# A windowed attention block on one core: wider stationaries for three groups of products on TensorE

## The chip, the core and the metric

One Trainium2 chip, one of its cores. The metric is the device time of one launch in microseconds (us). The program runs on one core, so no other core's span enters. All data are float32, apart from the small product that subtracts the row maxima from the scores, which is in bf16.

## The reference

The input is 16 images of 64 channels and 16x16 pixels. A shifted-window transformer block is computed: a normalization over the channels, a cyclic shift by 4, four 8x8 windows an image, attention of 8 heads inside each window, an output and a second projection, the shift undone, the first residual, a second normalization, a hidden layer of 256 with gelu, and the second residual.

```python
xn = _ln2d(x, norm1_g, norm1_b)
xn = jnp.roll(xn, shift=(-SHIFT, -SHIFT), axis=(2, 3))
windows = _window_partition(xn, win)
attn_out = _mha(windows, in_w, in_b, out_w, out_b)
attn_out = attn_out @ proj_w.T + proj_b
y = _window_reverse(attn_out, win, hp, wp, b)
y = jnp.roll(y, shift=(SHIFT, SHIFT), axis=(2, 3))
y = shortcut + y
z = _ln2d(y, norm2_g, norm2_b)
z = jnp.einsum('bchw,oc->bohw', z, fc1_w) + fc1_b[None, :, None, None]
z = jax.nn.gelu(z, approximate=False)
z = jnp.einsum('bchw,oc->bohw', z, fc2_w) + fc2_b[None, :, None, None]
return y + z
```

## The kernel before, in words

The 16 images are worked off as 8 tiles of two images ("images 0 to 7" in the text below are these tiles, k in the code), each 128 partitions by 256 elements (TOK). Channel-major data have 64 channels of one image of the pair on the lower and of the other on the upper 64 partitions. Everything stays in SBUF; inputs are loaded once at the start, results are stored in four steps of two tiles.

The five engines run programs written out by hand, each a sequence of slots t = 0 to 7 with work of several tiles in a fixed order; semaphores tie them together. In a slot, TensorE's order (`slot`, lines 526 to 558) is: scores of tile t+1 and transposed scores of tile t, first half (`scores_both`, into banks ps_s and ps_t, line 319); the product that subtracts the row maxima from the transposed scores (`shift_scores`, line 387); projections of queries, keys and values of tile t+3 (`project_qk`, line 293, and `project_v`, line 305, into ps_m); the values weighed by the probabilities, second half of tile t-1 (`weigh_values`, line 405, into ps_u); the output projection of tile t-2 (`project_out`, line 421, into ps_o); the second halves of scores and shift; transposes (lines 282 and 450); the weighed values of tile t, first half; and the sums over channels of y and of y squared of tile t-2 (`y_sum`, line 433, into ps_o), from which VectorE and ScalarE make the second norm's variance. After slot 7 a written-out tail holds the hidden layer (`fc1`, line 464, and `fc2`, line 480) with the last tiles' output projections and sums between them (lines 586 to 606).

The other engines feed this. VectorE (DVE) finds the row maxima (line 640), transposes small tiles and forms the first residual. ScalarE (ACT) copies projections out of PSUM, takes the exponentials (line 912), the squares of y (line 924) and gelu. POOL spreads the maxima (line 1043), computes the reciprocal roots (lines 1028 and 1052), widens them (line 1059) and adds two of the residuals. The SP queue issues the DMAs that copy queries and keys into masked form (line 252) and the stores.

A product on TensorE can occupy a part of the 128x128 array. A position names the part: `tile_position=(C * w, C * s)` with 64 rows and 64 columns makes four parts of 64*64, `(0, 32 * j)` four parts of 128*32. The profile prints the shape as rows*columns ("64*64"). The pieces that the change touches are these, before:

- queries and keys, per tile: 4 products of 64*64 over 256 moving columns;
- output projection, per tile: 8 products of 128*32 over 128 moving columns;
- sums of y and y squared, per tile: 16 products of 128*32, where 32 tokens are the stationary and two columns of ones (one for each image of the pair) move.

The products of biases that the prediction names (lines 495 and 497, `late_products_bias`) hold 64*128 weights and move one column.

Of the kernel before, what the change touches and what calls it, by code (L numbers as in the profile page):

```python
# [13 lines left out]
B, C, HH, WW = 16, 64, 16, 16  # L14
WIN, SHIFT = 8, 4
# [4 lines left out]
P = 128  # L20
TOK = HH * WW
TILES = B // 2
L = WIN * WIN
BLK = TOK // P
# [6 lines left out]
ALL = TILES * TOK  # L31
# [17 lines left out]
def swin_block_kernel(nc, x_tok_d, x_ch_d, early_d, ident_d, late_d, out_d):  # L49
    ctx = ExitStack()  # L50
    with ctx:
        def sb(name, shape, dtype=F32):
            return ctx.enter_context(nc.sbuf_tensor(name, shape, dtype))

        def bank(name, n=1):
            return ctx.enter_context(nc.psum_tensor(name, [P, n, 512], F32))
# [5 lines left out]
        x_ch = sb("x_ch", [P, ALL])  # L62
# [7 lines left out]
        ones2 = early[:, E_ONES:E_ONES + 2]  # L70
# [13 lines left out]
        w_qkv = sb("w_qkv", [P, 3 * C])  # L84
        b_qk = sb("b_qk", [P, 1])
        b_v = sb("b_v", [P, 1])
        w_out = sb("w_out", [P, 2, C])
# [13 lines left out]
        xn = sb("xn", [P, 2, TOK])  # L101
# [10 lines left out]
        attn = sb("attn", [P, TOK])  # L112
        y_all = sb("y_all", [P, ALL])
        y_sq = sb("y_sq", [P, TOK])
# [5 lines left out]
        rstd2_x = sb("rstd2_x", [P, 2, BLK, P])  # L120
# [6 lines left out]
        ps_m = bank("ps_m", 2)  # L127
        ps_u = bank("ps_u")
        ps_o = bank("ps_o")
# [138 lines left out]
        def _(pe):  # L268
# [17 lines left out]
            def project_qk(k):  # L286
                pe.wait_ge(xn_copied, k + 1)
                if k >= 2 * AHEAD + 1:
                    pe.wait_ge(z_done, k - 2 * AHEAD)
                for w in range(2):  # L290
                    r = slice(C * w, C * w + C)
                    for s in range(2):
                        ins = nc.tensor.matmul(ps_m[C * s:C * s + C, w, 0:TOK], w_qkv[r, C * s:C * s + C],  # L293
                                               xn[r, k % 2, :], start=True, stop=True, tile_position=(C * w, C * s))
                ins.then_inc(qk_projected, 1)

            def project_v(k):
# [12 lines left out]
            def project_qkv(k):  # L310
                project_qk(k)
                project_v(k)
# [97 lines left out]
            def project_out(k):  # L410
                pe.wait_ge(attn_done, k + 1)
                if k == 0:
                    pe.wait_ge(late_weights_made, 6)
                    pe.wait_ge(w_fc1_made, 1)
                if k >= 1:
                    pe.wait_ge(y_var_done, k)
                o4 = ps_o[:, 0, 0:TOK].rearrange("q (n u i) -> q n u i", n=BLK, u=2)
                for u in range(2):
                    for j in range(4):
                        w, c = j // 2, 32 * (j % 2)  # L420
                        ins = nc.tensor.matmul(o4[32 * j:32 * j + 32, :, u, :], w_out[:, u, c:c + 32],  # L421
                                               attn[:, w * P:(w + 1) * P], start=True, stop=True, tile_position=(0, 32 * j))
                ins.then_inc(out_projected, 1)

            def y_sum(k):
                pe.wait_ge(y_done, k + 1)
                pe.wait_ge(y_squared, k + 1)
                for n in range(BLK):
                    for s in range(2):
                        for j in range(4):  # L430
                            c = n * P + 32 * j
                            src = y_sq[:, c:c + 32] if s else y_all[:, k * TOK + c:k * TOK + c + 32]
                            ins = nc.tensor.matmul(ps_o[32 * j:32 * j + 32, 0, 4 * n + 2 * s:4 * n + 2 * s + 2], src, ones2,
                                                   start=True, stop=True, tile_position=(0, 32 * j))
                ins.then_inc(y_summed, 1)

            def y_spread(k):
# [88 lines left out]
            def slot(t):  # L526
# [14 lines left out]
                if t >= 2:  # L541
                    weigh_values(t - 1, 1)
                    project_out(t - 2)
# [13 lines left out]
                if t >= 2:  # L557
# [6 lines left out]
                             start=True, stop=True).then_inc(bias_product_done, 1)  # L564
# [4 lines left out]
                             start=True, stop=True).then_inc(w_in_mean_done, 1)  # L569
            warm_up(1)  # L570
            x_transpose(0)
            warm_up(2)
            pe.wait_ge(w_qkv_made, 1)
            project_qk(0)
            late_products_out()
            warm_up(2)
# [10 lines left out]
            fc1(0, 1)  # L587
            weigh_values(TILES - 1, 1)
            project_out(TILES - 2)
            fc1(1, 0)  # L590
            y_spread(TILES - 4)
            y_spread(TILES - 3)
            y_sum(TILES - 2)
            fc1(1, 1)
            project_out(TILES - 1)
            fc1(2, 0)
            y_sum(TILES - 1)
# [417 lines left out]
        def _(pool):  # L1015
# [39 lines left out]
            def ln2_widen(k):  # L1055
                pool.wait_ge(y_rstd_done, k + 1)
                if k >= 2:
                    pool.wait_ge(y_rstd_spread, k - 1)
                nc.gpsimd.tensor_scalar(rstd2_x[:, k % 2].rearrange("q n (w c) -> q n w c", w=2),  # L1059
                                        rstd2[:].unsqueeze(3).to_broadcast([P, BLK, 2, C]), 1.0, None,  # L1060
                                        op0=ALU.mult).then_inc(y_rstd_wide, 1)

# [104 lines left out]
```

## Time and profile before

| | us |
|---|---|
| time before, median of 2 runs (91.22 and 92.32) | 91.77 |
| the profiled execution | 91.43 |
| its span, first to last instruction | 89.6 |
| matmul in flight | 80.5 |
| weight loads in flight | 49.7 |
| DVE, ACT, POOL busy | 64.3, 50.8, 47.0 |

The profiled execution's own time is 1.8 us above its span: what lies around the span is launch and end. The granted TensorE clock of the whole run is 1.00, full speed. In the profile's rows PE is the matmul and PEld the weight load, which may overlap; a start is measured, the end of a matmul is modelled, so durations of single matmuls include their way through the array, and what one costs is read from start to start. "idle ... <-X" names who released the instruction; "issue" means that the profile shows nothing that it waited for.

### The profile page before, as it was taken

The numbers are of one execution on the slowest core, as the hardware profiler recorded it, in microseconds if no ns is written. First come the engines' busy times: TensorE is split into PE (matmuls) and PEld (weight loads), VectorE is DVE, ScalarE is ACT, GpSimd is POOL, SyncE is SP. The second block draws the span as 40 slices with busy tenths as digits, with TensorE's granted clock in tenths as the row PEclk, the third lists the DMA queues.
The fourth block names the chain that finished last, engine by engine and source line by source line (L and its number), as shares of the span: only waits on it lengthen the run. The fifth ranks groups of instructions, "written<-read, shape, count | busy, mean of one in ns | idle before, by whom it ended". The sixth has DMA issues, their size and how long they took to land.

```text
span 89.6 us, 4488 instructions
## 1 busy us (share of the span) xinstructions
PE 80.5 (90%) x1890; PEld 49.7 (55%) x1890; DVE 64.3 (72%) x208; ACT 50.8 (57%) x85; POOL 47.0 (52%) x64
## 2 busy tenths in 40 slices
PE   5997999797999998999899969697999999999960
PEld 5975756544774676577567636265564544143420
DVE  4999989989899799859869849389380764333160
ACT  0494998970579297097475526066359496353500
POOL 7989829982826706952913961925906225800000
PEclk9999999999999999999999999999999999999999
DMA  1899300111111111112021111000000000031233
GB/s 35 233 374 422 128 22 6 56 60 35 44 37 44 50 40 45 44 38 64 30 64 38 51 44 51 7 0 0 7 7 0 0 7 0 0 117 33 89 123 117
DMA packets 3620, 5.75 MB, mean 64 GB/s; under 512 B 1072, under 2 KB 1840, under 8 KB 3472
## 3 DMA queue, kind: packets, MB, share of 16 engines
q1 hardware_dynamic: 2736, 3.08, 10.5%
q10 hardware_dynamic: 864, 2.38, 7.1%
q8 instruction: 15, 0.25, 1.2%
q14 instruction: 5, 0.04, 0.2%
HBM read 2.64 MB, written 1.05 MB: 41 GB/s over the span
## 4 chain that ended last, share of the span: by engine, by line
PE 45%; POOL 18%; issue 17%; DVE 16%; ACT 0%; POOLq 0%; DVEq 0%
POOL max_x L1043 6%; PE ps_s L319 6%; PE ps_u L480 5%; POOL rstd L1052 4%; POOL rstd_x L1059 4%; PE ps_s L464 4%; PE ps_u L405 3%; DVE stats L620 3%; PE ps_t L464 3%; PE ps_t L319 3%; DVE row_max L640 3%; PE ps_m L464 2%; PE ps_o L480 2%; PE ps_m L293 2%; DVE masked L813 2%
## 5 line engine op out<-in xcount | busy, mean ns | idle before, releaser
L640 DVE TENSOR_REDUCE row_max<-ps_s 128x16 f32<-128x1024 f32 x15 | 18.2, 1215 | 4.2 <-PE ps_s L319 3.9
L319 PE MATMUL ps_s<-masked,qk 32*64 32x256 f32 x240 | 17.2, 386 | 3.0 <-issue 1.6
L912 ACT ACTIVATE probs<-ps_t 128x1024 f32<-128x1024 f32 x13 | 13.3, 1025 | 11.4 <-PE ps_t L387 11.3
L1043 POOL TENSOR_TENSOR max_x<-max_t,early 128x256 bf16<-128x256 bf16 x14 | 8.7, 618 | 18.7 <-DVE max_t L653 18.7
L319 PE MATMUL ps_t<-masked,qk 32*64 32x256 f32 x224 | 15.7, 388 | 0.1
L1052 POOL TENSOR_TENSOR rstd<-y_var,minus_half 128x4 f32<-128x4 f32 x8 | 8.3, 1034 | 7.4 <-DVE y_var L699 7.3
L319 PEld LDWEIGHTS ps_s<-masked,qk 32*64 32x64 f32 x240 | 8.4, 131 | 6.4 <-issue 3.6
L405 PE MATMUL ps_u<-probs,vz 128*32 128x64 f32 x512 | 10.8, 222 | 0.1
L405 PEld LDWEIGHTS ps_u<-probs,vz 128*32 128x32 f32 x512 | 8.0, 109 | 3.4 <-issue 3.1
L659 DVE STREAM_TRANSPOSE sums<-ps_u 128x512 f32<-128x512 f32 x8 | 5.7, 708 | 4.6 <-PE ps_u L405 4.6
L1028 POOL TENSOR_TENSOR rstd<-var,minus_half 128x4 f32<-128x4 f32 x8 | 8.4, 1054 | 1.0 <-DVE var L628 0.4
L319 PEld LDWEIGHTS ps_t<-masked,qk 32*64 32x64 f32 x224 | 7.2, 131 | 1.2 <-issue 0.8
L924 ACT ACTIVATE y_sq<-y_all 128x256 f32<-128x256 f32 x8 | 3.3, 417 | 7.3 <-DVE y_all L685 4.1
L271 PE MATMUL ps_t<-zeros 128*128 128x128 f32 x32 | 6.4, 359 | 1.0 <-DVE zeros L811 1.0
L1059 POOL TENSOR_SCALAR rstd_x<-rstd 128x256 f32<-128x256 f32 x8 | 6.9, 857 | 0.7
L881 ACT ACTIVATE qk<-ps_m,b_qk 128x512 f32<-128x512 f32 x7 | 4.8, 686 | 3.0 <-PE ps_m L305 2.9
L1085 POOL MEMSET masked<- 128x2048 f32 x3 | 5.4, 1805 | 1.8 <-DVE row_max L640 1.8
L271 PEld LDWEIGHTS ps_t<-zeros 128*128 128x128 f32 x32 | 5.6, 260 | 1.1 <-DVE zeros L811 1.0
L903 ACT ACTIVATE vz<-ps_m 64x256 f32<-64x256 f32 x16 | 6.0, 372 | 0.2
L387 PE MATMUL ps_t<-max_x,minus_sel 64*64 64x256 bf16 x104 | 5.4, 281 | 0.0
L293 PE MATMUL ps_m<-xn,w_qkv 64*64 64x256 f32 x64 | 5.1, 392 | 0.2
L421 PE MATMUL ps_o<-attn,w_out 128*32 128x128 f32 x128 | 5.0, 273 | 0.0
(113 smaller groups left out, 152.7 us busy)
## 6 DMA issues: line engine op xcount, KB each, us to landing
masked<-qk SPq DMA_DIRECT2D x54, 32.0 KB, 2.1
x_ch<-x_ch_d ACTq DMA_DIRECT2D x1, 1024.0 KB, 7.5
out_d<-result SPq DMA_DIRECT2D x3, 256.0 KB, 2.6
x_tok<-x_tok_d ACTq DMA_DIRECT2D x1, 512.0 KB, 5.5
late<-late_d ACTq DMA_DIRECT2D x1, 352.0 KB, 4.6
x_tok<-x_tok_d SPq DMA_DIRECT2D x2, 128.0 KB, 3.2
x_tok<-x_tok_d ACTq DMA_DIRECT2D x1, 256.0 KB, 4.2
out_d<-result SPq DMA_DIRECT2D x2, 128.0 KB, 2.1
```

The costliest lines, as they stand in the source:

```text
L271: nc.tensor.matmul(ps[:, 0, 0:P], zeros[:], zeros[:], start=True, stop=True)
L293: ins = nc.tensor.matmul(ps_m[C * s:C * s + C, w, 0:TOK], w_qkv[r, C * s:C * s + C], xn[r, k % 2, :], start=True, stop=True, tile_position ...
L319: return nc.tensor.matmul(ps[o:o + L, g, n * TOK:(n + 1) * TOK], qk[r:r + RG, b, w, t], masked[r:r + RG, b, :, w, t], start=(n == 0), stop ...
L405: ins = nc.tensor.matmul(u5[32 * h:32 * h + 32, w, n, :, g, :], vz[:, k % VB, w, n, SLOTS * g + h, :], probs[:, w, c:c + L], start=True, s ...
L464: ins = nc.tensor.matmul(fc1_bank(s, m)[:, w, :], w_fc1[r, m * P:(m + 1) * P], z_all[r, s * STEP:(s + 1) * STEP], start=True, stop=True, t ...
L480: ins = nc.tensor.matmul(fc2_bank(s, a)[C * w:C * w + C, 0, a:b], w_fc2_t[:, m * C:(m + 1) * C], hidden[:, s % 2, m, w, a:b], start=(m == ...
L640: nc.vector.tensor_reduce(row_max[:, w, 0:16], score_bank(k, w)[:].rearrange("q g (h j) -> q (g h) j", j=L), axis=AX.X, op=ALU.max).then_i ...
L912: nc.scalar.activation(probs[:, w, :], scores_t_bank(k, w)[:].rearrange("q g c -> q (g c)"), ACT.Exp).then_inc(probs_done, 1)
L1028: nc.gpsimd.tensor_tensor(rstd1[:, b, :], var1[:, b, :], minus_half[:], op=ALU.pow).then_inc(x_rstd_done, 1)
L1043: nc.gpsimd.tensor_tensor(max_x[:, k % 2, w, :].rearrange("q (c i) -> q c i", c=8), bf16_high(max_t[:, w, :]).unsqueeze(1).to_broadcast([P ...
L1052: nc.gpsimd.tensor_tensor(rstd2[:].rearrange("q n w -> q (n w)"), y_var[:].rearrange("q n w -> q (n w)"), minus_half[:], op=ALU.pow).then_ ...
L1059: nc.gpsimd.tensor_scalar(rstd2_x[:, k % 2].rearrange("q n (w c) -> q n w c", w=2), rstd2[:].unsqueeze(3).to_broadcast([P, BLK, 2, C]), 1. ...
```

## The change

Three groups of products get whole or half-width stationaries, and the layout of the channel-major tensors is changed to suit. The 128 partitions of a tile now hold 64 channels of the left and of the right column of windows in place of one image and the other, so that the 256 elements of a partition run over both images. Input `x_ch` and output are rearranged on the host; their shapes and the DMAs are as before.

- Queries and keys: one product of 64*128 for each half of the partitions, 2 in place of 4.
- Output projection: one product of 128*64 over all 256 columns for each half of the result, 2 in place of 8.
- Sums of the second norm: 128 tokens at once as a 128*128 stationary, 4 in place of 16.

The number of moving columns of the first two is the same in all (2 times 256 a row part); the waits and the other engines' programs are unchanged.

```diff
                 for w in range(2):
                     r = slice(C * w, C * w + C)
-                    for s in range(2):
-                        ins = nc.tensor.matmul(ps_m[C * s:C * s + C, w, 0:TOK], w_qkv[r, C * s:C * s + C],
-                                               xn[r, k % 2, :], start=True, stop=True, tile_position=(C * w, C * s))
+                    ins = nc.tensor.matmul(ps_m[:, w, 0:TOK], w_qkv[r, 0:2 * C], xn[r, k % 2, :],
+                                           start=True, stop=True, tile_position=(C * w, 0))
                 ins.then_inc(qk_projected, 1)
...
-                o4 = ps_o[:, 0, 0:TOK].rearrange("q (n u i) -> q n u i", n=BLK, u=2)
                 for u in range(2):
-                    for j in range(4):
-                        w, c = j // 2, 32 * (j % 2)
-                        ins = nc.tensor.matmul(o4[32 * j:32 * j + 32, :, u, :], w_out[:, u, c:c + 32],
-                                               attn[:, w * P:(w + 1) * P], start=True, stop=True, tile_position=(0, 32 * j))
+                    ins = nc.tensor.matmul(ps_o[C * u:C * u + C, 0, 0:TOK], w_out[:, u, :], attn[:],
+                                           start=True, stop=True, tile_position=(0, C * u))
                 ins.then_inc(out_projected, 1)
...
-                for n in range(BLK):
+                for w in range(BLK):
                     for s in range(2):
-                        for j in range(4):
-                            c = n * P + 32 * j
-                            src = y_sq[:, c:c + 32] if s else y_all[:, k * TOK + c:k * TOK + c + 32]
-                            ins = nc.tensor.matmul(ps_o[32 * j:32 * j + 32, 0, 4 * n + 2 * s:4 * n + 2 * s + 2], src, ones2,
-                                                   start=True, stop=True, tile_position=(0, 32 * j))
+                        src = y_sq[:, w * P:(w + 1) * P] if s else y_all[:, k * TOK + w * P:k * TOK + (w + 1) * P]
+                        ins = nc.tensor.matmul(ps_o[:, 0, 4 * w + 2 * s:4 * w + 2 * s + 2], src, ones2,
+                                               start=True, stop=True)
                 ins.then_inc(y_summed, 1)
...
-                nc.gpsimd.tensor_scalar(rstd2_x[:, k % 2].rearrange("q n (w c) -> q n w c", w=2),
+                nc.gpsimd.tensor_scalar(rstd2_x[:, k % 2].rearrange("q w (u c) -> q w u c", u=2),
                                         rstd2[:].unsqueeze(3).to_broadcast([P, BLK, 2, C]), 1.0, None,
                                         op0=ALU.mult).then_inc(y_rstd_wide, 1)
...
-    x_ch = xr.transpose(0, 2, 1, 3, 5, 4, 6).reshape(P, ALL)
+    x_ch = xr.transpose(5, 2, 1, 0, 3, 4, 6).reshape(P, ALL)
...
-    out = np.asarray(r.results[0]["out_d"]).reshape(2, C, TILES, HH // WIN, WW // WIN, WIN, WIN)
-    out = out.transpose(0, 2, 1, 3, 5, 4, 6).reshape(B, C, HH, WW)
+    out = np.asarray(r.results[0]["out_d"]).reshape(2, C, TILES, 2, HH // WIN, WIN, WIN)
+    out = out.transpose(3, 2, 1, 4, 5, 0, 6).reshape(B, C, HH, WW)
```

On TensorE the order of slot 4 in the kernel before reads as follows, from the shift of its first half to the scores of its second (ps_m takes the projections, ps_u the weighed values, ps_o the output projection; shapes are stationary columns x moving columns).

```order
L387 MATMUL ps_t<-max_x,minus_sel 64x8x32 x8
L293 MATMUL ps_m<-xn,w_qkv 64x256 x4
L305 MATMUL ps_m<-w_qkv,xn 64x64 x8
L405 MATMUL ps_u<-probs,vz 32x2x32 x16
L421 MATMUL ps_o<-attn,w_out 32x2x64 x8
L319 MATMUL ps_s<-masked,qk 64x256 x4
```

The same place after the change; the lines of the file are one to six lower.

```order
L386 MATMUL ps_t<-max_x,minus_sel 64x8x32 x8
L292 MATMUL ps_m<-xn,w_qkv 128x256 x2
L304 MATMUL ps_m<-w_qkv,xn 64x64 x8
L404 MATMUL ps_u<-probs,vz 32x2x32 x16
L417 MATMUL ps_o<-attn,w_out 64x256 x2
L318 MATMUL ps_s<-masked,qk 64x256 x4
```

Nothing changes its place; the second and the fifth row change their shape and their number. The end of the same slot on TensorE before, from the weighed values to the next slot's scores (early holds the ones):

```order
L405 MATMUL ps_u<-probs,vz 32x2x32 x16
L433 MATMUL ps_o<-early,y_all 32x2 x4
L433 MATMUL ps_o<-early,y_sq 32x2 x4
L433 MATMUL ps_o<-early,y_all 32x2 x4
L433 MATMUL ps_o<-early,y_sq 32x2 x4
L319 MATMUL ps_s<-masked,qk 64x256 x4
```

And after the change:

```order
L404 MATMUL ps_u<-probs,vz 32x2x32 x16
L427 MATMUL ps_o<-early,y_all 128x2
L427 MATMUL ps_o<-early,y_sq 128x2
L427 MATMUL ps_o<-early,y_all 128x2
L427 MATMUL ps_o<-early,y_sq 128x2
L318 MATMUL ps_s<-masked,qk 64x256 x4
```

Again the order stays, and each row of four products becomes one.

## Rows read from the trace of the kernel before

**Rows 1.** The page: busy shares, the instruction queue (packets, MB, share), the chain by engine.

```profile
PE 80.5 (90%) x1890; PEld 49.7 (55%) x1890; DVE 64.3 (72%) x208; ACT 50.8 (57%) x85; POOL 47.0 (52%) x64
...
q8 instruction: 15, 0.25, 1.2%
...
PE 45%; POOL 18%; issue 17%; DVE 16%; ACT 0%; POOLq 0%; DVEq 0%
```

**Rows 2.** Waits: waiter <- waited for: us in total, times, longest.

```profile
POOL max_x L1043 <- DVE max_t L653: 18.7, 11, 3.4
...
PE ps_s L319 <- DVE row_max L640: 0.9, 2, 0.7
...
PE ps_o L433 <- ACT y_sq L924: 0.7, 1, 0.7
```

**Rows 3.** Stretches: length, busy time (x instructions) of each engine, clock, DMA.

```profile
36.88:40.69 3.81, 3.80 (x126) 2.54 (x127) 2.64 (x7) 2.52 (x5) 2.53 (x5) 1.00 0.15 47
...
52.55:56.92 4.37, 3.40 (x126) 2.19 (x126) 2.23 (x6) 1.47 (x3) 2.36 (x4) 1.00 0.13 41
...
sum 24.02, PE 21.97 PEld 14.43 DVE 18.48 ACT 12.56 POOL 13.25; mean PE 3.66 PEld 2.40 DVE 3.08 ACT 2.09 POOL 2.21
```

**Rows 4.** Timeline of weight loads: start, length, line, count, [idle before <- releaser].

```profile
36.89 0.19 PEld L319 LDWEIGHTS ps_t<-masked,qk 32*64 32x64 f32 x5 [0.59 <-issue]
...
44.65 0.15 PEld L305 LDWEIGHTS ps_m<-w_qkv,xn 64*64 64x64 f32 x4 [0.39 <-issue]
...
48.42 0.14 PEld L405 LDWEIGHTS ps_u<-probs,vz 128*32 128x32 f32 x4 [0.24 <-issue]
...
52.55 0.14 PEld L319 LDWEIGHTS ps_s<-masked,qk 32*64 32x64 f32 x4 [1.03 <-issue]
...
56.93 0.13 PEld L319 LDWEIGHTS ps_s<-masked,qk 32*64 32x64 f32 x1 [1.27 <-issue]
```

**Rows 5.** Timeline of matmuls, slot 4: end of the shift, queries and keys, values.

```profile
43.58 0.28 PE L387 MATMUL ps_t<-max_x,minus_sel 64*64 64x256 bf16 x4
43.68 0.60 PE L293 MATMUL ps_m<-xn,w_qkv 64*64 64x256 f32 x8
44.12 0.28 PE L305 MATMUL ps_m<-w_qkv,xn 64*64 64x64 f32 x8
```

**Rows 6.** Timeline of matmuls, slot 4: last weighed values, output projection, scores.

```profile
45.34 0.24 PE L405 MATMUL ps_u<-probs,vz 128*32 128x64 f32 x4
45.39 0.62 PE L421 MATMUL ps_o<-attn,w_out 128*32 128x128 f32 x16
45.94 0.42 PE L319 MATMUL ps_s<-masked,qk 32*64 32x256 f32 x1
```

**Rows 7.** Timeline of matmuls, end of slot 3: last weighed values, sums, scores.

```profile
41.90 0.24 PE L405 MATMUL ps_u<-probs,vz 128*32 128x64 f32 x4
41.95 0.22 PE L433 MATMUL ps_o<-early,y_all 128*32 128x2 f32 x8
...
42.14 0.27 PE L433 MATMUL ps_o<-early,y_sq 128*32 128x2 f32 x8
42.39 0.43 PE L319 MATMUL ps_s<-masked,qk 32*64 32x256 f32 x2
```

**Rows 8.** Timeline of matmuls, slot 0: last values, products of biases, scores.

```profile
22.34 0.24 PE L305 MATMUL ps_m<-w_qkv,xn 64*64 64x64 f32 x4
...
22.51 0.60 PE L495 MATMUL ps_o<-early,late 64*128 64x1 f32 x4
22.97 0.36 PE L497 MATMUL ps_o<-early,late 64*128 64x1 f32 x2
23.30 0.45 PE L319 MATMUL ps_s<-masked,qk 32*64 32x256 f32 x4
```

**Rows 9.** Timeline of the wide layer: loads at its first shape, matmuls without a change.

```profile
67.29 0.30 PEld L464 LDWEIGHTS ps_s<-z_all,w_fc 64*128 64x128 f32 x4
67.83 0.19 PEld L464 LDWEIGHTS ps_t<-z_all,w_fc 64*128 64x128 f32 x2 [0.24 <-issue]
...
81.46 0.59 PE L464 MATMUL ps_s<-z_all,w_fc 64*128 64x512 f32 x2
81.89 1.02 PE L464 MATMUL ps_t<-z_all,w_fc 64*128 64x512 f32 x4
```

## The prediction, made before the run

> **What bounds the kernel now.** I read the page's shares first, then the chain, the waits, and last the timeline of TensorE. The page has a matmul in flight for 90% of the span and instruction fetches of 0.25 MB in 15 packets; the chain gives PE 45% and POOL 18% [rows 1]. A share of 90% does not yet say that TensorE sets the pace, and the chain runs through POOL in the middle, so the waits have to decide. POOL idles 18.7 us before the spread of the maxima, always for DVE, while matmuls wait 0.9 us for DVE's maxima and 0.7 us for ScalarE's squares in the whole program [rows 2]. So the others wait for TensorE. In the timeline one product follows the other from about 21 us to 86 us, and only the result's addition, its store and a few us at the start lie outside. What TensorE gains or loses there moves the end.
>
> There is one more thing in that stretch: pauses of the weight loads before which "issue" stands, 0.59, 0.39, 0.24, 1.03 and 1.27 us, 3.52 us together [rows 4]. They are no waits for data. Between the start of one block and the next (blocks cut where pauses end or would fall) the profile has some 126 matmuls and 126 loads, with a few semaphore instructions 256 instructions, and such a block takes 4.0 us in the mean and 4.37 us at most [rows 3]. The 15 fetches of the page divide TensorE's about 3,860 instructions into the same pieces of 256 (0.25 MB / 15 is 16 KB each). I read the pauses as TensorE outrunning its instruction fetch. In the six blocks no matmul was in flight for 24.02 - 21.97 = 2.05 us [rows 3]; the loads' idle time of 3.52 us is the other bound. I take the middle, 2.8 us.
>
> **The change part by part.** Every float32 product shows as two passes (four products of queries and keys are 8 matmuls), each with a load of its own. The sum is made on starts of matmuls.
>
> First, what a change of tile shape costs. Scores' shift and the projection of queries and keys have one shape, 64*64: the shift's second pass starts at 43.58, the projection at 43.68, 0.10 us for 256 bf16 columns [rows 5]. Between the output projection (128*32) and the scores (32*64), TensorE first finishes: the projection's 16 matmuls are 4 groups of 0.11 us and would end at 45.83, but the scores start at 45.94, 0.11 us later [rows 6]. Call it 0.10 us. Behind a change the first load is not hidden either: the second pass of the wide layer (64*128, 512 columns; the next loads start with it) comes 67.83 - 67.29 = 0.54 us after the first where the shape is new, and 81.89 - 81.46 = 0.43 us where it is not [rows 9], so 0.10 us for 128 columns; by proportion 0.05 us for 64 and 0.03 us for 32. These rows show several pairs of shapes, but not the step from 128*32 to 128*64 that the output projection now makes. There the trace leaves 0 to 0.15 us open and I take the 0.15 us of the other pairs.
>
> By the Trainium skill, TensorEngine Tiling, section Tiling Modes (Key Properties), going to another tiling mode drains TensorE, while going to another tile of the same mode does not. By that rule the new shapes pay a drain at each border, and a sum without it would be about 2 us lower; the gap in rows 6 agrees with the rule.
>
> Queries and keys, 4 products of 64*64 into 2 of 64*128. The same 256 columns in two passes, so nothing is gained in streaming. Before: 43.58 to 44.12, 0.54 us [rows 5]. After: 0.20 (shape) + 0.22 and 0.10 (first pass with an open load) + 0.21 and 0.10 (second pass, shape) + 0.05 (open load of the values' projection) = 0.88 us: 0.34 us more, 0.35 with the rounding of unrounded starts. That is for images 4 to 7: 1.4 us. Images 1 to 3 already come behind a change of shape (scores ahead), so 0.2 us each; image 0 has the weight products of shape 64*128 behind it and stays even. Images 1 and 2 stand where TensorE waits for DVE anyway (the 0.9 us of rows 2), so I count image 3 alone. Together 1.6 us; 2.0 us if that cover is gone.
>
> Output projection, 8 products of 128*32 over 128 columns into 2 of 128*64 over 256. Streaming is the same again: before 4 groups of 0.11 us, after 2 of 0.21 us. Before: last group of the weighed values 45.34 to scores 45.94, 0.60 us [rows 6]. After: 0.15 + 0.21 + 0.05 + 0.31 = 0.72 to 0.74 us. That is 0.14 us more for six of the eight images; the last one stands between two wide layers and changes shape on both sides today too, and image 4's is followed by the wait for the squares. 0.8 us.
>
> Sums of the second norm, 16 products of 128*32 into 4 of 128*128, all with 2 moving columns. Here the load is everything. With four column tiles the loads of four 32-column pieces run side by side: 32 passes start between 41.95 and about 42.23, and from the last weighed values to the scores it is 41.90 to 42.39, 0.49 us [rows 7]. A whole 128-column load has no partner. The nearest row is the product of biases with 128 columns held and one moving: four passes take 22.51 to 22.97, 0.115 us each, two more and the change of shape 0.33 us, and the step in is 22.34 to 22.51, 0.17 us [rows 8]. Eight such passes: 0.17 + 0.46 + 0.23 + 0.33 = 1.19 us, against 0.49: 0.70 us more, 0.69 with unrounded starts. Below, the loads could be hidden whole (0 to be added); above, nothing in the rows is slower than the first pass's 0.13 us, which adds 1 us in all. I take the row. Eight images would be 5.5 us. Some falls into waits: image 0's sums stand ahead of a wait of about 0.27 us, image 4's start late for the squares (0.7 us of rows 2), and image 6's come behind whole 128*128 transposes, without a change of shape. That takes off 0.3 us: 5.2 us.
>
> So TensorE gets 1.6 + 0.8 + 5.2 = 7.6 us more to do. Against it stand the pauses. The change takes out 640 of the 3,860 instructions (8 an image in queries and keys, 24 in the output projection, 48 in the sums). In the stretch of the six blocks 256 instructions go (two images' queries and keys, four output projections, three sums) and about 3.3 us come in (0.7 + 0.5 + 2.1): five blocks in 24.0 - 2.8 + 3.3 = 24.5 us, 4.9 us for 256 instructions, over the 4.37 us that the slowest fetch took [rows 3]. So the pauses go: -2.8 us, between -2.05 and -3.52.
>
> The net is +4.8 us. DVE, ScalarE and POOL keep their instructions; POOL's widening has another order of the same 128x256 elements, and the two layouts in memory have the same rows of the same size. What is late next is unchanged: TensorE. The profiled execution took 91.43 us (span 89.6 and 1.8 around it), 0.3 us under the median of the two runs, 91.77. 91.43 + 4.8 = 96.3 us.
>
> **The rivals.** (a) The pauses stay, because the fetch is late for another reason than the rate (the loads of the masked copies on the same queues). For it: the pauses lie in the stretch with many such copies. Against it: they lie 256 instructions apart, and a block without them exists (36.88 to 40.69, 3.81 us). Time: 91.43 + 7.6 = 99.1 us.
>
> (b) The middle goes by POOL's and DVE's chain, as the chain of waits has it, and TensorE's extra time between 34 and 62 us vanishes in slack, with the pauses. What is left is outside: output projections of images 0, 5 and 6 (0.42), queries and keys of images 3 and 4 (0.55), sums of images 5 to 7 (0.75 + 0.65 + 0.65), 3.0 us: 94.4 us. Against it speaks POOL's idle time of 18.7 us.
>
> (c) The other side: TensorE pays by instruction and not by load, and loads and changes of shape hide behind the matmuls in flight. Place: the sums, where 32 passes become 8; price: nothing added and 2.8 us of pauses gone, 88.6 us. It decides as soon as the three parts add less than 2.8 us together, that is if a 128-column load in the sums costs under 0.04 us where rows 8 have 0.115. Against it: those rows have no moving work to speak of either, and still step at the load's pace.
>
> The Trainium skill's TensorEngine Tiling, section Performance Considerations (Instruction Overhead), has a rule in this direction: each matmul carries some 60 cycles whatever its moving size, so that fewer are better. By that figure alone the 192 passes fewer in the sums would be about 4.8 us, an estimate from the page at 2.4 GHz; rows 7, with 32 passes in 0.28 us, go against it, since side by side they pass one by one in 0.01 us.
>
> **How the numbers follow.** My forecast 0.74, (a) 0.11, (b) 0.11, (c) 0.04. The likeliest is 96.3 us. Its own bounds: pauses 2.05 to 3.52 give 95.6 to 97.0; the unseen 0.15 us of the output projection's step takes off up to 0.9; first passes of 0.13 us and the covers counted above add up to 1.7. Toward (a) and (b) I go from 94.0 to 99.2 us, which leaves out (c) and the tails. 2% of 91.77 is 1.8 us, about what a measurement of this kernel tells from no change: slower means above 93.6 us. Forecast, (a) and (b) lie there but for a part of (b) and of the low tail: slower 0.89, within 2% 0.07, faster 0.04.
>
> **What would show it.** In the profile after: sums whose 8 passes step 0.11 us and take 1.1 to 1.2 us from weighed values to scores; the queries' and keys' two passes 0.32 us apart; gaps of 0.2 us ahead of both; no pauses with "issue" of more than 0.3 us before scores; 1,570 matmuls instead of 1,890, 12 or 13 fetches. I am wrong if the sums step faster than 0.08 us (then c), if POOL's wait for the maxima shrinks by what TensorE gains (then b), or if blocks of 256 instructions still end in pauses (then a).

## The result, and the profile after

The change makes the kernel slower: ratio 1.0345 to the kernel before, 95% interval 1.0291 to 1.0399. The median over all eleven runs is 99.32 us against 92.05, but in most of these runs the granted TensorE clock was below full for a part of the time, so the ratios here go by the runs within 1.5% of each kernel's fastest, and the profile is of a run at full clock. The profiled execution took 94.94 us, with a span of 93.1 us where it had been 89.6: 3.5 us more, where the prediction had 4.8.

The page of the changed kernel, with the lines that answer to [rows 1]:

```profile
span 93.1 us, 3848 instructions
...
PE 86.0 (92%) x1570; PEld 52.4 (56%) x1570; DVE 65.0 (70%) x208; ACT 51.4 (55%) x85; POOL 47.1 (51%) x64
...
q8 instruction: 12, 0.20, 0.9%
...
PE 57%; DVE 17%; issue 11%; POOL 11%; ACT 0%; POOLq 0%
```

TensorE has 640 instructions fewer (320 matmuls, 320 loads), three fetches fewer, and is busy for longer. The chain now goes through it for 57% of the span.

The waits of the changed kernel, against [rows 2]:

```profile
POOL max_x L1037 <- DVE max_t L647: 18.4, 11, 3.6
...
PE ps_o L427 <- ACT y_sq L918: 1.3, 2, 0.7
```

POOL waits for the maxima as long as before, so TensorE's extra work didn't go into POOL's slack. A wait of the sums for the squares has come up a second time (once before, [rows 2]).

Blocks of 256 instructions of the changed kernel, as [rows 3] has them before:

```profile
35.01:39.68 4.67, 4.67 (x128) 3.34 (x128) 3.34 (x7) 2.68 (x5) 4.34 (x7) 1.00 0.15 46
...
49.62:54.06 4.44, 4.44 (x137) 3.12 (x135) 3.78 (x10) 2.17 (x4) 2.51 (x3) 1.00 0.15 48
...
sum 24.35, PE 23.66 PEld 15.69 DVE 18.60 ACT 12.93 POOL 14.03; mean PE 4.73 PEld 3.14 DVE 3.72 ACT 2.59 POOL 2.81
```

Five blocks take 24.35 us, 4.9 us each, and none of the pauses of [rows 4] is left. The 0.69 us without a matmul are the new wait for squares; without them it is 4.7 us each, so that the 4.9 of the prediction is met with the help of a wait that it didn't have. Loads do stand idle for 0.39 us with "issue" ahead of some scores (at 47.66, for one), where the prediction wanted nothing above 0.3; that is the change of shape behind the output projection, and it doesn't recur every 256 instructions.

Timeline of matmuls in slot 4: shift, queries and keys, values (against [rows 5]):

```profile
45.13 0.41 PE L386 MATMUL ps_t<-max_x,minus_sel 64*64 64x256 bf16 x8
45.47 0.70 PE L292 MATMUL ps_m<-xn,w_qkv 64*128 64x256 f32 x4
46.10 0.28 PE L304 MATMUL ps_m<-w_qkv,xn 64*64 64x64 f32 x3
```

The second pass of the shift starts 0.14 us into it, at 45.27; from there to the values it is 0.83 us against 0.54 before, and the values' own open load is another 0.05. The output projection in the same slot (against [rows 6]):

```profile
46.91 0.23 PE L404 MATMUL ps_u<-probs,vz 128*32 128x64 f32 x3
47.08 0.65 PE L417 MATMUL ps_o<-attn,w_out 128*64 128x256 f32 x4
47.66 0.43 PE L318 MATMUL ps_s<-masked,qk 32*64 32x256 f32 x2
```

0.75 us against 0.60. The gap ahead of the projection is 0.17 us where it was 0.05: the step from 128*32 to 128*64, of which no row had told, behaves like the other changes of shape. The sums at the end of slot 3 (against [rows 7]):

```profile
42.92 0.24 PE L404 MATMUL ps_u<-probs,vz 128*32 128x64 f32 x4
43.09 0.38 PE L427 MATMUL ps_o<-early,y_all 128*128 128x2 f32 x2
...
43.78 0.36 PE L427 MATMUL ps_o<-early,y_sq 128*128 128x2 f32 x2
44.08 0.43 PE L318 MATMUL ps_s<-masked,qk 32*64 32x256 f32 x2
```

1.16 us against 0.49, and the last two of the eight passes start at 43.78, six passes after 43.09: 0.115 us each, the pace of [rows 8].

What came that was not forecast is in slot 5. First the kernel before, from the scores to the sums of image 3 (timeline of all engines, image 3's residual is made in two steps on ScalarE and POOL):

```profile
51.39 0.42 PE L319 MATMUL ps_s<-masked,qk 32*64 32x256 f32 x1
...
52.55 0.44 PE L319 MATMUL ps_s<-masked,qk 32*64 32x256 f32 x4 [0.73 <-issue]
...
52.92 0.73 POOL L1065 TENSOR_TENSOR y_all<-y_part,x_ch 128x256 f32<-128x256 f32 x1
...
53.60 0.41 PE L387 MATMUL ps_m<-max_x,minus_sel 64*64 64x256 bf16 x8
53.69 0.42 ACT L924 ACTIVATE y_sq<-y_all 128x256 f32<-128x256 f32 x1 [1.69 <-POOL y_all L1065]
...
54.42 0.22 PE L433 MATMUL ps_o<-early,y_all 128*32 128x2 f32 x8
```

And the same place after the change:

```profile
53.55 0.45 PE L318 MATMUL ps_s<-masked,qk 32*64 32x256 f32 x4
...
54.60 0.41 PE L386 MATMUL ps_m<-max_x,minus_sel 64*64 64x256 bf16 x8
...
54.94 0.65 PE L404 MATMUL ps_u<-probs,vz 128*32 128x64 f32 x32
54.96 0.73 POOL L1059 TENSOR_TENSOR y_all<-y_part,x_ch 128x256 f32<-128x256 f32 x1
...
55.72 0.42 ACT L918 ACTIVATE y_sq<-y_all 128x256 f32<-128x256 f32 x1 [1.58 <-POOL y_all L1059]
...
56.28 0.35 PE L427 MATMUL ps_o<-early,y_all 128*128 128x2 f32 x2 [0.69 <-ACT y_sq L918]
```

Two things are to be seen. The scores take 54.60 - 53.55 = 1.05 us without a pause and took 53.60 - 51.39 = 2.21 with one: the pause cost 1.16 us, more than the 1.03 us for which the loads stood idle. And the pause had covered something: POOL's residual and ScalarE's square ended at 54.11, before the sums were due at 54.42. After the change they end at 56.14, while the sums are due some 0.15 us behind the last weighed values of 55.37, at 55.52. They start at 56.28, 0.76 us late.

### The profile page after: what moved, and what is told of

Read it like the earlier page. It is cut to its first block, busy times and chain, and to the rows that moved or that the text cites. A ratio compares the mean times of both kernels' runs of the same rounds, so it can differ in the third digit from the quotient of the medians.

```text
span 93.1 us, 3848 instructions
## 1 busy us (share of the span) xinstructions
PE 86.0 (92%) x1570; PEld 52.4 (56%) x1570; DVE 65.0 (70%) x208; ACT 51.4 (55%) x85; POOL 47.1 (51%) x64
## 3 DMA queue, kind: packets, MB, share of 16 engines
HBM read 2.64 MB, written 1.05 MB: 40 GB/s over the span
## 4 chain that ended last, share of the span: by engine, by line
PE 57%; DVE 17%; issue 11%; POOL 11%; ACT 0%; POOLq 0%
PE ps_s L318 8%; PE ps_o L427 6%; PE ps_u L404 6%; PE ps_u L474 5%; DVE stats L614 3%; PE ps_s L458 3%; POOL rstd L1046 3%; POOL max_x L1037 3%; PE ps_o L417 3%; PE ps_t L458 3%; PE ps_t L318 3%; POOL rstd_x L1053 3%; PE ps_m L292 3%; PE ps_t L386 3%; DVE row_max L634 3%
## 5 line engine op out<-in xcount | busy, mean ns | idle before, releaser
L1037 POOL TENSOR_TENSOR max_x<-max_t,early 128x256 bf16<-128x256 bf16 x14 | 8.7, 618 | 18.4 <-DVE max_t L647 18.4
L318 PE MATMUL ps_s<-masked,qk 32*64 32x256 f32 x240 | 16.4, 387 | 0.8 <-DVE row_max L634 0.6
L318 PEld LDWEIGHTS ps_s<-masked,qk 32*64 32x64 f32 x240 | 7.7, 131 | 4.5 <-issue 1.5
L427 PE MATMUL ps_o<-early,y_all 128*128 128x2 f32 x32 | 5.9, 253 | 1.4 <-ACT y_sq L918 1.3
L427 PEld LDWEIGHTS ps_o<-early,y_all 128*128 128x128 f32 x32 | 4.8, 190 | 2.9 <-POOL y_all L1059 1.6
L292 PE MATMUL ps_m<-xn,w_qkv 64*128 64x256 f32 x32 | 5.6, 427 | 0.2
```

What stands on the lines that cost most here:

```text
L292: ins = nc.tensor.matmul(ps_m[:, w, 0:TOK], w_qkv[r, 0:2 * C], xn[r, k % 2, :], start=True, stop=True, tile_position=(C * w, 0))
L318: return nc.tensor.matmul(ps[o:o + L, g, n * TOK:(n + 1) * TOK], qk[r:r + RG, b, w, t], masked[r:r + RG, b, :, w, t], start=(n == 0), stop ...
L427: ins = nc.tensor.matmul(ps_o[:, 0, 4 * w + 2 * s:4 * w + 2 * s + 2], src, ones2, start=True, stop=True)
L1037: nc.gpsimd.tensor_tensor(max_x[:, k % 2, w, :].rearrange("q (c i) -> q c i", c=8), bf16_high(max_t[:, w, :]).unsqueeze(1).to_broadcast([P ...
```

## The experiments

The theory tested: TensorE sets the end; a wide load in the sums and each change of tile shape cost what the rows say; and the kernel before is held back by instruction fetch, 256 instructions at a time, which the change relieves. The ratios compare with runs of the kernel before beside them on the same chip. The times of e3, e4, e7 and e9 are set against the 94.94 us of the changed kernel, which was not run beside them. Their own ratios (e3 1.0485, 1.0313 to 1.0658; e4 1.0479, 1.0434 to 1.0524; e7 1.0248, 1.0157 to 1.0339) don't rank them against the 1.0345 of the change: the kernel before, whose time wanders, took 89.90 to 90.49 us in the runs used beside e3 and e4, and 91.22 us at the least in those beside the change. What these four show therefore rests on their traces.

**e1, narrow sums.** The changed kernel with

```diff
-                for w in range(BLK):
+                for n in range(BLK):
                     for s in range(2):
-                        src = y_sq[:, w * P:(w + 1) * P] if s else y_all[:, k * TOK + w * P:k * TOK + (w + 1) * P]
-                        ins = nc.tensor.matmul(ps_o[:, 0, 4 * w + 2 * s:4 * w + 2 * s + 2], src, ones2,
-                                               start=True, stop=True)
+                        for j in range(4):
+                            c = n * P + 32 * j
+                            src = y_sq[:, c:c + 32] if s else y_all[:, k * TOK + c:k * TOK + c + 32]
+                            ins = nc.tensor.matmul(ps_o[32 * j:32 * j + 32, 0, 4 * n + 2 * s:4 * n + 2 * s + 2], src, ones2,
+                                                   start=True, stop=True, tile_position=(0, 32 * j))
```

> The changed kernel with the sums of the second norm put back to 16 products of 128*32; queries, keys and output projection stay wide. Theory (TensorE sets the end; a 128-column load in the sums costs 0.11 us, a change of shape 0.1 us, and instructions come at 256 per 3.8 to 4.4 us): the eight sums give back 4.5 us and the new wait for the squares of image 3 goes (0.8), but with 48 instructions more a slot, blocks of 256 again need less than 4 us and pauses of about 1 us in all return: 90.5 to 91.5 us against 94.9 of the changed kernel. Rival 1, the pauses have nothing to do with the number of instructions and belong to the place: all 4.2 us of them come back, 93.8. Rival 2, they are gone for good with the new layout: 89.6. Rival 3, the sums are not what cost: above 94.

Measured: 90.14 us in the profiled execution, ratio 1.0017 (0.9957 to 1.0076). The wide sums are what makes the change slow: without them the wider queries, keys and output projection are even with the kernel before, although TensorE works 2.5 us longer for them. Rivals 1 and 3 fall. Of the 1 us of pauses that I expected, one of 0.29 us showed (slot 5's first scores, in which a block of 256 instructions ends), and the sums gave back 5.1 us between weighed values and scores in place of 4.5, so the time lies just under the expected range. Rival 2, 89.6 us, is only 0.4 us under the lowest run; that one pause speaks against it, not the time. One expectation failed: the wait for image 3's squares did not go.

```profile
PE ps_o L429 <- ACT y_sq L920: 1.2, 2, 0.6
```

There are two such waits as in the changed kernel, though the sums are narrow. So the new wait doesn't come from the width of the sums. It comes with the loss of the pause ahead of it: in e2 to e6, e8 and e9 too the second scores of slot 5 pass without a pause, in 1.05 us, and image 3's sums wait.

**e2, wide sums alone.** The same edit the other way, in the kernel before.

> The kernel before with only the sums made wide (4 products of 128*128). Theory: +4.5 us of loads and shape changes, about +0.8 for a wait for squares made by POOL and ScalarE in slot 5, and 192 of 256 instructions of the change's saving, so most of the 4.2 us of pauses go and some 0.5 us stay: 92.5 to 93.5 us. Rival, the pauses do not depend on the number of instructions: 91.4 + 5.3 = 96.7. Rival, the sums cost nothing and the pauses go: 87.5.

Measured: 93.79 us in the profiled execution, 93.09 and 94.47 in two other runs, ratio 1.0417 (1.0236 to 1.0598). Only the lowest time is inside the range, and the ratio is above it, since 93.5 us would be 1.023. The wait for image 3's squares was 1.0 us. The rival at 87.5 is out. The rival at 96.7 would be 1.058, still inside the interval; the trace decides against it, as from 30 to 60 us no load stands idle with "issue" before it for more than the 0.39 us of a change of shape, where the kernel before has up to 1.27.

**e3, queries and keys in four products**, and **e4, output projection in 4 products of 128*32**, both in the changed kernel. e4's edit:

```diff
                 for u in range(2):
-                    ins = nc.tensor.matmul(ps_o[C * u:C * u + C, 0, 0:TOK], w_out[:, u, :], attn[:],
-                                           start=True, stop=True, tile_position=(0, C * u))
+                    for c in (0, 32):
+                        ins = nc.tensor.matmul(ps_o[C * u + c:C * u + c + 32, 0, 0:TOK], w_out[:, u, c:c + 32], attn[:],
+                                               start=True, stop=True, tile_position=(0, C * u + c))
```

> The changed kernel with queries and keys back in four products of 64*64. Theory: their two passes of 0.32 us, the two changes of shape and the open load of the values go, 0.35 us for images 5 to 7 and 0.2 us for images 3 and 4, in all 1.4 us, and no pause returns (8 instructions more in some slots): 93.5 us. Rival, the step is slack because the copies on ScalarE and the masks on the SP queue behind it are not waited for: 94.9, no change.

> The changed kernel with the output projection in 4 products of 128*32 over all 256 columns in place of 2 of 128*64. The streaming is the same (four column tiles side by side, two passes of 0.21 us); the shape is that of the weighed values ahead of it, so no change of shape there and no open load. Theory: 0.14 us less for seven images, 1.0 us, 94.0 us. Rival, the step between 128*32 and 128*64 is free and the projection's time is streaming alone: 94.9, no change.

Measured: e3 93.71 to 95.01 us in four runs, e4 94.33 and 94.35, against 94.94. e3's times scatter too much to settle 1.4 us; its trace shows most of it: from slot 2's scores to slot 5's, where the queries and keys of images 5 to 7 lie, it takes 19.86 us and the changed kernel 20.95. The rows of e3, slot 4, are those of [rows 5] again:

```profile
45.69 0.60 PE L293 MATMUL ps_m<-xn,w_qkv 64*64 64x256 f32 x8
46.12 0.28 PE L305 MATMUL ps_m<-w_qkv,xn 64*64 64x64 f32 x8
```

e4 gained 0.6 of the 1.0 us. Its projection follows the weighed values without a gap,

```profile
46.55 0.29 PE L404 MATMUL ps_u<-probs,vz 128*32 128x64 f32 x8
46.66 0.61 PE L418 MATMUL ps_o<-attn,w_out 128*32 128x256 f32 x8
47.20 0.44 PE L318 MATMUL ps_s<-masked,qk 32*64 32x256 f32 x3
```

with two groups of weighed values 0.06 us apart in the first row, then 0.54 us from projection to scores. Its trace shows where a part of the rest went: from the last weighed values to the sums of image 3, which wait for squares, it is 0.91 us in the changed kernel and 1.02 here, and ahead of image 6's sums 0.11 and 0.26. The change of shape is real; the streaming alone is not the cost.

**e5 and e6, the same 64 instructions more a tile, in both kernels.** e5 issues the 16 narrow products twice in the kernel before; e6 issues them ahead of the 4 wide ones in the changed kernel, which write over them.

> The kernel before with the 16 products of 128*32 of the sums issued twice, the second time over the first: 64 instructions more a tile, which TensorE itself passes in 0.28 us. Theory (256 instructions per 3.8 to 4.4 us): in the slots that already stand at that pace (3 to 6) 64 instructions cost 1.0 us each, elsewhere 0.28, in all about +5 us over the kernel before, with longer pauses 256 instructions apart. Rival, the pauses are not tied to the number of instructions: 8 x 0.28 = +2.2 us.

> The changed kernel with the same 16 products of 128*32 issued ahead of the 4 wide ones, which write over their result: the same 64 instructions more a tile as in the run before this one. Theory: here a slot is long enough for its instructions (about 4.4 us for 256), so only TensorE's own 0.28 us a tile come in: +2.2 to +2.8 us over the changed kernel. Rival, an instruction costs its 16 ns anywhere: +5 us here too.

The totals (98.43 and 98.34 us at best) don't help, since the granted clock fell late in both profiles (to 0.50 from 62 to 66 us in e5's); the stretch ahead of that does. e5, blocks of 256 instructions, and the loads at the starts of three of them:

```profile
39.81:43.99 4.18, 3.11 (x133) 2.22 (x126) 2.99 (x10) 2.00 (x4) 1.24 (x2) 1.00 0.14 43
...
sum 20.51, PE 17.68 PEld 12.01 DVE 13.85 ACT 9.65 POOL 9.77; mean PE 3.54 PEld 2.40 DVE 2.77 ACT 1.93 POOL 1.95
```

```profile
44.00 0.15 PEld L440 LDWEIGHTS ps_o<-early,y_sq 128*32 128x32 f32 x6 [1.15 <-issue]
...
48.53 0.13 PEld L319 LDWEIGHTS ps_s<-masked,qk 32*64 32x64 f32 x1 [1.02 <-issue]
...
52.62 0.14 PEld L440 LDWEIGHTS ps_o<-early,y_sq 128*32 128x32 f32 x4 [1.26 <-issue]
```

e6, the same:

```profile
43.28:47.47 4.19, 4.19 (x143) 3.10 (x132) 2.58 (x7) 1.83 (x5) 2.51 (x3) 1.00 0.15 48
...
sum 20.94, PE 20.94 PEld 14.17 DVE 15.72 ACT 11.18 POOL 11.48; mean PE 4.19 PEld 2.83 DVE 3.14 ACT 2.24 POOL 2.30
```

In e5 five blocks have 20.51 - 17.68 = 2.83 us without a matmul, where six blocks of the kernel before had 2.05; the pauses have moved to other products (three of them into the doubled sums) and still lie 256 instructions apart, at the same places in the count as before: counted through TensorE's records, every pause of [rows 4] and each of these three stands 193 or 194 behind a multiple of 256. From slot 3's scores to slot 6's, three tiles, e5 takes 22.50 us and the kernel before 19.36: 1.05 us a tile for work of 0.28 us. A wait for image 3's squares that the kernel before doesn't have is in it, 0.74 us in all:

```profile
PE ps_o L433 <- ACT y_sq L931: 0.6, 1, 0.6
```

Without it e5 pays 0.80 us a tile. In e6 the same stretch goes from 20.29 to 21.22 us, 0.31 us a tile, with the same wait for squares in both kernels, and e6's five blocks have no pause. So the pauses go by the number of instructions and not by the place, and the price of an instruction depends on whether the slot is longer than its fetches.

The fetches themselves are in the trace. In the kernel before, packets of 16 KB on the instruction queue start at 34.07, 42.02, 45.91, 49.92 and 54.51 us, and the five pauses end at 36.89, 44.65, 48.42, 52.55 and 56.93, each 2.4 to 2.8 us behind such a start.

The Trainium skill, Runtime: NRT & Kernel Launch, section Instruction fetch mechanics, says that instructions come in blocks of 16 KiB, 256 of them, through a queue of the sequencer's own while the block before is executed, and that a boundary costs little. The traces agree with the size, 256 between the pauses; they don't agree that a boundary is always cheap, as five of them cost 0.37 to 1.45 us each in the kernel before (worked out in the next section).

**e7, e10, e11, e12, residuals on VectorE.** One line, and the residuals of images 3 and 4 are made on VectorE like all others:

```diff
-        SPLIT = (TILES - 5, TILES - 4)
+        SPLIT = ()
```

> The changed kernel with the residuals of images 3 and 4 on VectorE like all others, and not in two steps on ScalarE and POOL. Theory: the two waits ahead of the sums of images 3 and 4 (0.8 and 0.7 us over the plain step) are POOL's residual and the square behind it; with VectorE's 0.47 us in their place they go, -1.0 to -1.5 us, 93.4 to 93.9 us. Rival, VectorE is then late with the maxima in slots 5 and 6, and TensorE waits for those: 94.9 or more.

e7 took 93.50, 93.50 and 93.51 us in three of four runs, 1.44 us less than the changed kernel, and no wait of the sums for squares is left in its trace. In its slot 5 the square is early and the sums follow the weighed values (timeline of all engines):

```profile
53.97 0.47 DVE L679 SCALAR_TENSOR_TENSOR y_all<-ps_o,b_out,x_ch 128x256 f32<-128x256 f32 x1
...
54.48 0.42 ACT L918 ACTIVATE y_sq<-y_all 128x256 f32<-128x256 f32 x1 [0.96 <-DVE y_all L679]
...
55.52 0.38 PE L427 MATMUL ps_o<-early,y_all 128*128 128x2 f32 x2
```

So the two waits are shown as POOL's and ScalarE's path, and VectorE isn't late.

**e8, output projection alone**: e4's products in the kernel before, with the new layout, sums and queries as before.

> The kernel before with only the output projection changed, in the new layout: 4 products of 128*32 over all 256 columns in place of 8 over 128. Shape and streaming stay; 16 instructions a tile go. Theory: nothing but the pauses gets shorter, 16 x 16 ns = 0.25 us in each of slots 3 to 6: about -1 us, 0.989 of the kernel before. Rival, pauses not tied to the number of instructions: 1.000.

Measured: 0.9802 (0.9680 to 0.9923); 89.08 us at best. Taking out 16 instructions a tile, with as many columns moved as before, made the kernel faster; the rival's 1.000 lies outside the interval. The trace agrees: from slot 3's scores to slot 6's it takes 18.51 us, the clock at 1.00, where the kernel before takes 19.36.

**e9, sums with 64-column stationaries**, in the changed kernel:

```diff
-                        src = y_sq[:, w * P:(w + 1) * P] if s else y_all[:, k * TOK + w * P:k * TOK + (w + 1) * P]
-                        ins = nc.tensor.matmul(ps_o[:, 0, 4 * w + 2 * s:4 * w + 2 * s + 2], src, ones2,
-                                               start=True, stop=True)
+                        for h in (0, C):
+                            c = w * P + h
+                            src = y_sq[:, c:c + C] if s else y_all[:, k * TOK + c:k * TOK + c + C]
+                            ins = nc.tensor.matmul(ps_o[h:h + C, 0, 4 * w + 2 * s:4 * w + 2 * s + 2], src, ones2,
+                                                   start=True, stop=True, tile_position=(0, h))
```

> The changed kernel with the sums in 8 products of 128*64 (two column tiles) in place of 4 of 128*128. Theory (the load's time goes by the columns of one tile, and loads of different column tiles run side by side): from the last weighed values to the scores 0.75 to 0.85 us in place of 1.13 and of the 0.47 of the kernel before; eight of them 2.4 us less, of which the waits for squares and a few short pauses (16 instructions more a tile) take back about 0.8: 93 to 93.5 us against 94.9. Rival, each product of the sums costs its 0.11 us whatever the width: no change from 94.9.

Measured: 92.01 us, a single run without a ratio, and the sums at the end of slot 3:

```profile
43.01 0.28 PE L429 MATMUL ps_o<-early,y_all 128*64 128x2 f32 x4
...
43.38 0.26 PE L429 MATMUL ps_o<-early,y_sq 128*64 128x2 f32 x4
43.57 0.45 PE L318 MATMUL ps_s<-masked,qk 32*64 32x256 f32 x4
```

Six pairs of passes in 0.37 us, 0.06 us a pair, half of the 0.115 us that one 128-column pass takes. From the start of the last weighed value to the scores it is 0.71 us, between the 0.47 of the kernel before and the 1.13 of the changed one, measured alike. The columns to be loaded per tile are the price, and tiles side by side share it. The time is below what was expected: 0.71 is shorter than the 0.75 to 0.85 that I had put, and no pause and no longer wait took anything back.

**e10, the best version**: e8 with the one line of e7. **e11**: the kernel before with that line alone. **e12**: e1 with it.

> The kernel before with the output projection in 4 products of 128*32 over all columns and the residuals of images 3 and 4 on VectorE. Theory: 89.1 us, the least of the output projection alone, less the wait for image 4's squares (0.7 to 0.8): 88.2 to 88.6 us, 0.965 to 0.975 of the kernel before. Rival, VectorE is late with the maxima: 89 or more.

> The kernel before with only the residuals of images 3 and 4 on VectorE. Theory: the wait for image 4's squares (0.8 us) goes, but the pauses stay, and the fetch that stood ready after the wait becomes the next pause for a part of it: 90.5 to 91.2 us, 0.985 to 0.995 of the kernel before. Rival, all of the wait is given back to the next pause: 1.000.

> The changed kernel with narrow sums (16 products of 128*32) and the residuals of images 3 and 4 on VectorE; queries, keys and output projection stay wide. Theory: 90.1 us of narrow sums alone less the two waits for squares (0.7 and 0.8 over the plain step), of which short pauses take back some: 88.7 to 89.3 us. Rival, VectorE is late: 90 or more.

Measured: e10 0.9769 (0.9705 to 0.9832), 88.57 to 89.44 us in five of six runs, the fastest of all; e11 0.9893 (0.9805 to 0.9982), inside its range, its rival of 1.000 just outside the interval; e12 0.9854 (0.9744 to 0.9965), with 89.22 and 89.27 us inside its range and 90.53 in a third run. Matmuls wait no longer for VectorE's maxima in them than in the kernel before (0.7 to 0.9 us in all, 0.9 before). e10 lies just above its range, and pauses are left in it:

```profile
55.46:59.37 3.91, 3.14 (x127) 1.98 (x126) 3.83 (x12) 2.17 (x3) 1.53 (x3) 1.00 0.01 4
```

In this block 0.77 us pass without a matmul, in the place where the wait for the squares had been. So a part of that wait is given back to fetch, as was expected of e11.

## Why the prediction came out as it did

Direction and mechanism were right; the net was 1.3 us too high. Two terms were mis-sized, and both errors lifted the forecast: the sums were put 0.7 us too high, the worth of the pauses 1.4 us too low. A wait of 0.8 us that was not seen made up for a part. That the time fell into the range is in part luck: the bounds of the sum itself, 95.6 to 97.0, don't hold it; without the unseen wait it would have been some 94.2 us (94.94 - 0.76), at the low end of the range; and the room below 95.6 had been left for rival (b), which is false, and for a step of the output projection that did cost its 0.15 us. (91.43 + 4.8 is 96.2; the 96.3 is a slip.) Term by term, from starts of matmuls in the two traces:

| term | predicted us | measured us |
|---|---|---|
| queries and keys | +1.6 | +1.48 |
| output projection | +0.8 | +0.98 |
| sums | +5.2 | +4.52 |
| wait for image 3's squares | 0 | +0.76 |
| pauses of instruction fetch | -2.8 | -4.22 |
| sum | +4.8 | +3.52 |

- Queries and keys: 0.36 us each for images 5 to 7, where 0.35 was worked out, 0.2 each for images 3 and 4. I had put image 4 behind the shift; in slot 1 the weighed values stand between, so it was behind a change of shape already. e3 shows the 1.1 us of images 5 to 7.
- Output projection: 0.15 us a tile for all but the last, where 0.14 was worked out for six, and the cover that I gave image 4 did not exist: that wait moved along with TensorE and is as long as before.
- Sums: 0.66 to 0.72 us for images 1, 2 and 5, where 0.69 was worked out, but 0.39 to 0.59 for the other five, which stand beside a wait or the hidden layer; for this the prediction took off 0.3 us in all, and it was 1.0. The pace of the load, the heart of this term, was that of the nearest row.
- The pauses are the step that failed most. I bounded their worth by the time without a matmul (2.05 us) and by the loads' idle time (3.52) and took the middle; the upper figure was no bound. From start to start, compared with undisturbed groups of the same products, the five pauses cost 0.77, 0.47, 0.37, 1.16 and 1.45 us, 4.2 us. In all five the loads' idle time was the smaller figure. For the scores the trace suggests why: their two banks normally run side by side, and where a pause parts them, one finishes alone. I have not tested that reason.
- "What is late next is unchanged: TensorE" was wrong for slot 5. A pause of 1.16 us had covered POOL's residual and ScalarE's square; when it went, 0.76 us of it came back as a wait. e1 shows the wait without the wide sums, and e7 that it is POOL's and ScalarE's path.

Rival (a), pauses for another reason, falls by e5 and e6; rival (b), POOL's chain, by POOL's wait of 18.4 us, 18.7 before; rival (c), payment by instruction alone, by e2 and e9, though its core is true within a limit: in the slots of e5, shorter than their fetches, the 64 instructions cost 0.80 us, 12 ns each, without the wait for squares, and in those of e6 5 ns.

Left open: how far ahead the fetch runs. Blocks of 3.0 to 3.8 us passed without a pause in e1 and e10 where others of 3.9 us ended in one. e3's and e4's totals are too few to confirm the two smaller terms by time alone; their traces do. And no run changes the layout alone, which e8 and e10 have too; POOL's widening, the one instruction that walks its elements in another order, took 857 ns on average in both kernels.

## What to carry to other kernels

A wider stationary saves instructions but not load time. Column tiles load side by side, so for products with few moving columns narrow ones beat one wide one: 128 columns of the sums took some 0.04 us in four tiles ([rows 7]), 0.06 in two (e9) and 0.11 in one. Every change of tile shape cost about a tenth of a microsecond and an open load in this kernel. Count TensorE's instructions per slot against the time the slot takes: where pauses with "issue" before them lie 256 instructions apart, as here in blocks of about 4 us, they are the fetch, and the cheap gain is to drop instructions without touching shape or load (e8, e10). When a stall goes, look at what it had covered on the other engines before booking the whole of it.

## What the runs showed of the hardware that was not expected

At a granted clock of 0.99 to 1.00, two kernels without pauses repeat their time almost to the digit (94.93 to 94.94 us in four runs of the changed kernel, 93.50 to 93.51 in three of e7), while the kernel before, which stands at the fetch's pace, spread from 89.90 to 92.54 us on one chip. The pauses are not all of it: e3, whose trace shows none either, took 93.71 and 94.47.

The granted clock fell to 1.2 GHz in the middle of several profiles, and e3's shows what TensorE did before. Stretches of e3, columns as in [rows 3]:

```profile
62.00:63.00 1.00, 0.34 (x16) 0.21 (x5) 0.97 (x4) 0.73 (x2) 0.24 (x1) 1.00 0.00 0
63.00:64.00 1.00, 1.00 (x12) 0.98 (x15) 0.50 (x2) 0.71 (x2) 0.62 (x1) 1.00 0.00 0
64.00:66.00 2.00, 2.00 (x18) 0.80 (x10) 0.16 (x1) 0.07 (x1) 1.51 (x2) 0.51 0.03 8
...
74.00:78.00 4.00, 4.00 (x26) 1.45 (x30) 0.16 (x1) 2.57 (x3) 1.89 (x2) 0.54 0.00 0
```

TensorE waited for image 4's squares for most of 62 to 63, then had the wide sums, loads with two moving columns each, until 64; from there the clock stood at half for some 14 us although matmuls were in flight throughout, and returned during the hidden layer. What makes it fall is not shown. The changed kernel's own profile has the same wait and the same sums at the same place and kept the full clock:

```profile
62.00:64.00 2.00, 1.34 (x28) 1.20 (x20) 1.50 (x5) 1.40 (x3) 0.89 (x2) 1.00 0.00 0
64.00:66.00 2.00, 2.00 (x58) 1.12 (x54) 0.58 (x2) 0.43 (x2) 1.48 (x2) 1.00 0.03 8
```

And e8, whose sums are narrow, fell to 0.52 from 64 to 66 us as well, while e10, with narrow sums and without those waits, kept 1.00 in its profile.
